# Attention stage: order and offset of two input copies in SyncE's step

### Which function is being tuned?

```python
h = h + _L0_attn_ref(_layernorm(h, axis=-1), Wqk_w, Wqk_b, Wv_w, Wv_b, Wo_w, Wo_b)

def _L0_attn_ref(x, Wqk_w, Wqk_b, Wv_w, Wv_b, Wo_w, Wo_b):
    ...
    scores = jnp.einsum('bhqd,bhkd->bhqk', q, k)
    attn = jax.nn.softmax(scores, axis=-1) / jnp.asarray(HEAD_DIM ** 0.5, x.dtype)
    out = jnp.einsum('bhsl,bhlv->bhsv', attn, v)
    out = jnp.transpose(out, (0, 2, 1, 3)).reshape(b, n, H * E)
    return out @ Wo_w.T + Wo_b
```

### Which lines change?

SyncE issues `load` before `store_pair` within a step, and `reload` takes the image before (s - 1 in place of s); buffers, waits and all other stages stay.

```diff
-                    pipeline(sp, [(store_pair, -5), (load, 3), (turn_h, 1), (turn_l, 1), (store, -3), (reload, 0),
+                    pipeline(sp, [(load, 3), (store_pair, -5), (turn_h, 1), (turn_l, 1), (store, -3), (reload, -1),
                                   (ffn_in, 0), (bias_rows, 0), (quant_out, -1), (quant_in, 1)], 8, 28)
```

### Where does the old version spend its time?

How to read it: one execution, slowest core, us unless ns; L and a number is a source line. 1 busy time by engine, 2 the same in 40 slices (tenths; PEclk the granted TensorE clock), 3 DMA queues, 4 the chain that set the end, 5 groups by cost and what they waited for, 6 DMA issues and landing times. The chain is left out here.

```text
span 1911.3 us, 36419 instructions
## 1 busy us (share of the span) xinstructions
PE 1689.9 (88%) x13774; PEld 1132.7 (59%) x13835; DVE 1439.4 (75%) x3038; ACT 812.8 (43%) x1339; POOL 199.3 (10%) x416
## 2 busy tenths in 40 slices
PE   2587989799999958899999999999999999999842
PEld 1476878688788836555555555556565555555411
DVE  7999766788888745368778787878787878787754
ACT  6699456576677753022323232323232322323210
POOL 1000012223323210000000000000000000000000
PEclk8788977788898856999999999999999999999976
DMA  1255579778787744432424242424243333333210
GB/s 47 65 139 128 127 214 247 232 229 232 233 238 226 207 139 90 103 69 62 105 58 104 60 104 61 104 61 99 66 88 77 85 80 78 87 74 93 48 41 14
DMA packets 353725, 220.58 MB, mean 115 GB/s; under 512 B 299873, under 2 KB 321649, under 8 KB 353649
## 3 DMA queue, kind: packets, MB, share of 16 engines
q1 hardware_dynamic: 353344, 219.42, 45.1%
q10 hardware_dynamic: 304, 0.13, 0.1%
HBM read 76.56 MB, written 71.64 MB: 78 GB/s over the span
## 5 line engine op out<-in xcount | busy, mean ns | idle before, releaser
L1782 ACT ACTIVATE tw_q<-tw_yb 128x1024 bf16<-128x1024 f32 x32 | 33.8, 1057 | 430.5 <-DVE tw_yb L1523 430.5
L1631 PE MATMUL tw_h<-w_quant,tw_qT 128*128 128x512 bf16 x482 | 112.6, 387 | 17.2 <-DMA tw_qT<-tw_q 10.2
L1794 POOL TENSOR_TENSOR tw_s<-tw_v,tw_mhalf 128x1 f32<-128x1 f32 x32 | 48.6, 1520 | 757.6 <-DVE tw_v L1534 757.6
L1699 PE MATMUL tw_h<-w_quant,tw_q2T 128*128 128x512 bf16 x481 | 111.4, 385 | 12.0 <-DMA tw_q2T<-tw_q 10.3
L773 PE MATMUL at_qkv<-at_xT,at_wpair 128*128 128x128 f16 x1024 | 100.6, 276 | 23.0 <-DVE at_mean L1162 21.5
L773 PEld LDWEIGHTS at_qkv<-at_xT,at_wpair 128*128 128x128 f16 x1024 | 94.6, 132 | 25.3 <-issue 20.1
L1754 ACT ACTIVATE tw_hb<-tw_hb 128x1024 f32<-128x1024 f32 x32 | 33.8, 1057 | 156.8 <-DVE tw_hb L1884 156.8
L256 PE MATMUL tok_out<-w_ffn,tok_g 128*128 128x256 f32 x192 | 65.6, 427 | 38.8 <-DVE w_ffn L404 20.8
L1631 PEld LDWEIGHTS tw_h<-w_quant,tw_qT 128*128 128x128 bf16 x512 | 50.4, 99 | 79.4 <-DMA tw_qT<-tw_q 17.9
L1620 PE MATMUL tw_y<-w_ffn,tw_xT 128*128 128x512 f16 x256 | 97.3, 380 | 0.0
L1621 PE MATMUL tw_y<-w_ffn,tw_xT 128*128 128x512 f16 x256 | 97.3, 380 | 0.0
(11 more groups left out here) (575 smaller groups left out, 5025.0 us busy)
## 6 DMA issues: line engine op xcount, KB each, us to landing
w_quant<-x_scratch SPq DMA_DIRECT2D x64, 512.0 KB, 4.5
x_scratch<-tok_st SPq DMA_DIRECT2D x64, 256.0 KB, 4.3
x_scratch<-w_quant SPq DMA_DIRECT2D x32, 512.0 KB, 2.9
xp_scratch<-w_quant SPq DMA_DIRECT2D x32, 512.0 KB, 4.4
tw_x<-x_scratch SPq DMA_DIRECT2D x32, 512.0 KB, 4.6
out<-tw_ob SPq DMA_DIRECT2D x32, 512.0 KB, 5.2
w_ffn<-in_L_ffn_w SPq DMA_DIRECT2D x32, 256.0 KB, 4.3
w_ffn<-in_L_ffn_W_org SPq DMA_DIRECT2D x8, 512.0 KB, 5.4
```

The lines of the kernel that those rows point to most:

```text
L1631: last = pe.matmul(h[:, cols], qT[:, kt, :], w["w1"][:, kt, cols], start=(kt == 0), stop=(kt == KT - 1))
L1699: last = pe.matmul(h[:, cols], q2T[:, kt, :], w["w3"][:, kt, cols], start=(kt == 0), stop=(kt == KT - 1))
```

### How fast was the old version?

| | before |
|---|---|
| median of 3 runs | 1917.15 us (1914.91 to 1921.87) |
| profiled execution: time, span | 1913.09 us, 1911.3 us |
| mean granted TensorE clock | 0.902 of full speed |
| busy: PE, DVE, ACT, POOL | 88%, 75%, 43%, 10% of the span |
| busy from 420 to 460 us: PE, DVE, ACT of 40 us | 39.59, 32.10, 27.04 us |
| granted clock, 420 to 460 us and 540 to 580 us | 0.83, 0.95 |

### Faster or slower?

Change in run time: -1.2%.

The changed kernel took 1893.66 us (median of 4 runs, 1888.64 to 1902.53) against 1916.2 us of the kernel before in the same comparison. The ratio is 0.9882, with a 95% interval of 0.984 to 0.9924: 22.6 us less, between 14.6 and 30.7 us.

The account below looks back on a forecast made before the run. It took TensorE, nearly always busy in the attention loop, as the limit, so only waits reaching it or lowering its clock count. Between bounds of 7 and 21.5 us it took 12 us: 1905 us, range 1891 to 1919 us.

Parts of the forecast that it names:

- a late input reaches TensorE through VectorE: Attention loop: late `load` idles VectorE in `norm_a` (1.63 us), delaying `mean_out`; the next projection waits 1.20 us.
- SyncE's wait for the residual would go: Attention loop, `reload` of image s - 1: SyncE's 39.7 us of waiting, 2.1 us a step, should go.
- the later copy would still be in time: Attention loop: `reload`, issued for image s - 1, still has most of a step to land.
- in steps which also issue `quant_in`: There the wait for ScalarE stays ahead of `load`; only the gain from passing the 512 KB `store_pair` is sure.
- TensorE's 4.2 us of waiting for the mean between 420 and 660 us: Lower bound: TensorE's wait for `mean_out` in 19 steps, scaled to 32 steps, gives 7 us.
- 21.5 us, the same wait over the whole stage: Upper bound of the gain: TensorE's wait for `mean_out` over the whole attention stage.
- The way to no gain that the forecast named: Early steps keep their waits behind weights, elsewhere TensorE limits: only some 4 us go, 1913 us; no separate chance given.
- TensorE is nearly always busy: Attention loop: a wait elsewhere costs time only where it reaches TensorE or lowers its clock.
- a second effect that the forecast named but did not price: Attention loop: a wait elsewhere can also cost time by lowering TensorE's clock; no size given.

### Why the time came out as it did, and where the forecast was too small

The main cause: the input for the layer norm arrived late, VectorE waited for it, and TensorE's next projection waited for VectorE. It arrived late above all because SyncE, which issues every transfer in order, stood still in the middle of each step until the residual sum of that step was done, and issued the weights, the quantisation's transfers and the next input only then. Issuing the second copy of the input one step later takes that wait away (72.9 us of SyncE's time at this copy from 300 to 720 us before, none after). The layer norm's wait for its input fell from 40.2 to 14.2 us in that stretch. With the later copy alone the kernel took 1899.14 us, 14.4 us less; with the input ahead of the store alone it took 1907.7 us, 8.0 us less; both together, 22.6 us less. When SyncE was made to wait for the same residual sum again, at the store (91.7 us, a somewhat longer hold than the old one), the changed kernel took 1914.1 us, 0.9993 of the kernel before.

The forecast was 1905 us, a gain of 12 us; measured were 1893.66 us and 22.6 us, near the lower end of the stated range, 1891 to 1919 us. The mechanism was right, its size too small. Point by point:

- That a late input reaches TensorE through VectorE was right. In a kernel whose layer norm reads the first two images over and over and so never waits, with every transfer left in its place, the time was 1876.24 us, some 35 us less.
- That SyncE's wait for the residual would go, and that the later copy would still be in time, was right: no residual sum waits for its input after the change, only for TensorE (11.5 us).
- That in steps which also issue `quant_in` (weights to be quantised, for whose buffer SyncE waits for ScalarE) the input would still be held was right. From the eighth residual sum on, the layer norm's waits that are left, 7.6 us, all lie in the steps after such an issue; in the others they went from 6.6 us to none. SyncE's wait for ScalarE even grew, from 9.9 to 25.9 us.
- The size was wrong. The forecast put the gain between 7 us, worked out from TensorE's 4.2 us of waiting for the mean between 420 and 660 us, and 21.5 us, the same wait over the whole stage, and took 12 us; the measured gain lies just above even the second. What was removed of that wait is 14.3 us (21.5 to 7.2 us), and of TensorE's idle time in the stage 17.9 us (31.6 to 13.7 us). The stretch from 420 to 660 us was the wrong place to read the rate from: it lies wholly in the quieter loop. Of 42.2 us that the layer norm waited in the whole stage, 26.6 us lay in the first steps, up to the eighth residual sum, and the change cut those to 8.2 us; TensorE's wait for the mean fell there from 15.3 to 2.6 us.
- The way to no gain that the forecast named, that the early steps would keep their waits behind the weights, is where it erred most. Their length fell from 108.1 to 98.4 us. With the changed kernel's SyncE made to wait for the residual sum in these steps alone, they took 108.25 us again, and only 7.1 us of the gain were left. The weights are issued by the same SyncE, behind the same wait. Freed of it, they go out earlier (in one early step 2.4 us), the input behind them is issued earlier too (2.1 us there), and these steps move the same bytes at 261 instead of 238 GB/s.
- That TensorE is nearly always busy, so that only its visible waits count, holds for the loop (248.85 of 259.57 us) and not for the early steps (92.44 of 108.10 us). In the loop there is a second effect that the forecast named but did not price: TensorE's busy time fell by 4.9 us, about half of the loop's gain in the one profile, with the granted clock rising from 0.86 to 0.88.

The 8.0 us that the input ahead of the store brought alone are measured, but not that its place in the queue counts besides its earlier issue (by 0.64 us in a step). The Trainium skill, "DMA: Bandwidth & Descriptors", section "Queues, rings and completion order", says that each of the DMA engines takes up a queue's descriptors in order. The store fits that: behind the input it lands 6.5 us after its issue, ahead of it 4.4 us (medians in the loop). The input does not show it: ahead of the store it lands 5.8 us after its issue, behind it 5.4 us.

What stays open is the size of the loop's part. Two kernels without any wait for the input in the loop's steps that do not follow `quant_in` (the later copy alone, and the change held in the early steps) showed no gain in the loop in their one profile each (262.6 and 259.2 us, both at a clock of 0.84, against 259.6 us before), while the change showed 9.6 us at 0.88. Whether the clock rose because the waits went, or differed by execution, these runs don't tell.

### What carries over to other kernels?

In a queue that one engine issues in order, a wait holds everything behind it, not only its own transfer; a transfer with time to spare should be asked for late enough that its wait is already satisfied, and the one that is needed next should stand first. Price a wait by the stage in which it is longest, not by the steady loop: here the first steps, which also load weights, held 26.6 of the 42.2 us. Taking a wait away altogether, with the transfers left in place, tells what all of it is worth, and so what a reordering can still bring; here that was 35 us, 28 to 43 by the interval, against the change's 22.6. But look at what the difference consists of: the kernel without the wait had no less idle time on TensorE than the changed one (17.3 and 13.7 us), only a higher clock.

### What did the runs show of the hardware that was not expected?

In the loop's steps length and granted clock mostly go together: 238.9 us at 0.91, 250.0 at 0.88, 259.6 at 0.86 and 262.6 at 0.84 in four kernels with the same matmuls there (three others took 259.2 to 261.3 us at 0.84 to 0.85). The projection's 16 matmuls took 1.05 us in some steps and 1.87 us in others, among them those right after TensorE had waited 3.12 or 6.07 us, but also steps with no wait before them. The levels of that clock are 1.2 and 2.4 GHz, and the stretches mix the two. The Trainium skill, "TensorE: Matmul & The Clock Gate", section "HAM oscillation — how this bites in real kernels", describes a matmul kernel whose waits for data send the clock down again and again. The rows bear that out in part: the loop with the least idle time of TensorE (4.0 us) has the highest clock, 0.91, but with the same 6.0 us of idle time one kernel was granted 0.88 and another 0.84. One profile of each can't show the cause.

SyncE's time to issue one and the same transfer varies: a load of 512 KB took 1.79 us to issue in an early step, right behind seven other transfers, and 0.35 us in the loop. That a full queue is the reason was not tested.

The last four steps took 49.0 us in the kernel before, in the changed one and with the input ahead of the store alone (clock 0.72), and 43.7 to 45.3 us in the other four (0.81 to 0.82). The orders of the transfers don't divide the kernels that way, and no run explains it; a difference of 4 us between two single profiles is thus no proof by itself.
